# Value products issued four key steps at a time, with a ring of eight steps' exponentials

## The diff under test

In the first query group the value products of four steps are issued together, at every fourth step (steps 4, 8, ... 32), where before those of two steps were issued at every second. They now stand after both parts of the next step's scores, where they stood between the two. The exponentials of the first group go alternately into the old ring of four steps (`prob0`) and a second one of four (`prob1`), in an area that the feed-forward's tiles use later; an exponential waits for the products of eight steps before it rather than four. The second group goes on in twos, with `prob0` alone.

```diff
--- before.py
+++ after.py
@@ -203,6 +203,8 @@
         hid = cut(NFR * GN).rearrange("p (r n) -> p r n", r=NFR)
         hlo = cut(8 * SO, F16).rearrange("p (f n) -> p f n", f=8)
         hid1 = cut(NPAIR * 2 * P).rearrange("p (r f n) -> p r f n", r=NPAIR, f=2)
+        cut = area3()
+        prob1 = cut(PR * G0 * GN)
         on = sb("on", [P, KV0, SO])
         mneg = sb("mneg", [P, len(MT) + 2 * NH], F16)
         warm = sb("warm", [P, BANK], F16)
@@ -465,6 +467,14 @@
 
             last = exp_steps(c)[1]
             return sum(len(pieces(n)) for n in range(last)) + [p[0] for p in pieces(last)].index(c) + 1
+
+        PV_STEPS = 4
+
+        def prob_at(step):
+
+            if step >= SB:
+                return prob0, step % PR * STEP
+            return (prob0, prob1)[step // PR % 2], step % PR * STEP
 
         def exps_ending(step):
 
@@ -791,7 +801,8 @@
                         e.wait_ge(thr_done, THR_OPS)
                 e.wait_ge(exp_done, exp_count(step + 1))
                 for h in range(G0):
-                    last = MM(psum[QD * h:QD * h + QD, 7, 0:n], V0[:, kt, GJ[r][1], :], prob0[:, (step % PR) * STEP + h * n:(step % PR) * STEP + (h + 1) * n],
+                    ring, at = prob_at(step)
+                    last = MM(psum[QD * h:QD * h + QD, 7, 0:n], V0[:, kt, GJ[r][1], :], ring[:, at + h * n:at + (h + 1) * n],
                               start=(kt == 0), stop=(kt == NK - 1), tile_position=(0, QD * h))
                 last.then_inc(pv_done, 1)
 
@@ -878,11 +889,12 @@
                 else:
                     if step + 1 < NST:
                         scores0(step + 1, 0)
-                    if step >= 2 and step % 2 == 0:
-                        products(step - 2)
-                        products(step - 1)
                     if step + 1 < SB:
                         scores0(step + 1, 1)
+                    many = PV_STEPS if step <= SB else 2
+                    if step and step % many == 0:
+                        for n in range(step - many, step):
+                            products(n)
 
             def out0_early(g):
 
@@ -1346,13 +1358,15 @@
                 for c in exps_ending(step):
                     e.wait_ge(st_ready, piece_count(c))
                     if c < CHUNKS:
-                        at, cols = c * BANK % (PR * STEP), BANK
-                        before = exp_steps(c - PR * STEP // BANK)[1] if c >= PR * STEP // BANK else -1
+                        turn = PR * STEP // BANK
+                        ring, at, cols = (prob0, prob1)[c // turn % 2], c % turn * BANK, BANK
+                        before = exp_steps(c - 2 * turn)[1] if c >= 2 * turn else -1
                     else:
-                        at, cols, before = step % PR * STEP, G0 * group_size(step), step - PR
+                        ring, at = prob_at(step)
+                        cols, before = G0 * group_size(step), step - (2 * PR if step - SB < PR else PR)
                     if before >= 0:
                         e.wait_ge(pv_done, before + 1)
-                    act.activation(prob0[:, at:at + cols], bank(exp_bank(c))[:, 0:cols], ACT.Exp,
+                    act.activation(ring[:, at:at + cols], bank(exp_bank(c))[:, 0:cols], ACT.Exp,
                                    scale=float(D0) ** -0.5).then_inc(exp_done, 1)
```

## What the kernel has to compute

```python
q = (hidden_states @ Wq).reshape(b, s, 16, 16)     # k, v: 4 heads; rotary on the first 8 columns
scores = jnp.einsum('bhsd,bthd->bhst', q, k) * scale
attn = jax.nn.softmax(scores, axis=-1)
out = jnp.einsum('bhst,bthd->bshd', attn, v)
return out.reshape(b, s, 256) @ Wo
```

## Baseline

| what | value |
|---|---|
| median of 3 runs | 187.72 us (187.41 to 209.2) |
| the profiled execution, its own time | 187.46 us |
| its span, slowest core | 185.7 us |
| granted TensorE clock, all cores | 1.000 |
| PE busy (TensorE matmul) | 174.7 us, 94% |
| DVE (VectorE) / POOL (GpSimd) / ACT (ScalarE) busy | 145.1 / 113.2 / 106.8 us |
| chain that ended last, by engine | PE 46%, POOL 26%, DVE 19%, issue 6%, ACT 1% |

### Profiler output for the unedited kernel

How to read it: one execution, slowest core, us unless ns; L and a number is a source line. 1 busy time by engine, 2 the same in 40 slices (tenths; PEclk the granted TensorE clock), 3 DMA queues, 4 the chain that set the end, 5 groups by cost and what they waited for, 6 DMA issues and landing times.

```text
span 185.7 us, 4492 instructions; the slowest of 8 cores (184.3 to 185.7 us)
## 1 busy us (share of the span) xinstructions
PE 174.7 (94%) x1697; PEld 106.1 (57%) x1697; DVE 145.1 (78%) x302; ACT 106.8 (58%) x237; POOL 113.2 (61%) x129
## 2 busy tenths in 40 slices
PE   7989898999999999999999999999999999999793
PEld 2447652554545534445655555666546878798582
DVE  6579979968797866569788898649999969972663
ACT  2056769678888759868574923342416565455340
POOL 6378420099999999960543519897479856470100
DMA  5669999999300000000000000222100131000001
GB/s 161 176 154 280 228 394 295 306 323 283 54 0 4 0 0 4 0 2 4 0 4 0 5 0 0 46 36 35 18 0 4 28 55 23 0 0 4 0 0 57
DMA packets 13684, 13.83 MB, mean 74 GB/s; under 512 B 5632, under 2 KB 12000, under 8 KB 13408
## 3 DMA queue, kind: packets, MB, share of 16 engines
q1 hardware_dynamic: 12960, 13.03, 25.5%
q10 hardware_dynamic: 704, 0.52, 1.2%
HBM read 12.24 MB, written 0.26 MB: 67 GB/s over the span
## 4 chain that ended last, share of the span: by engine, by line
PE 46%; POOL 26%; DVE 19%; issue 6%; ACT 1%; POOLq 0%; DVEq 0%
PE psum L859 9%; POOL work L2022 7%; POOL t L2020 7%; PE psum L659 5%; POOL t L2024 5%; PE psum L975 5%; PE psum L826 3%; PE psum L794 3%; PE psum L944 3%; PE psum L962 3%; PE psum L781 2%; PE psum L913 2%; DVE mneg L1678 2%; POOL area L2029 2%; PE psum L735 2%
## 5 line engine op out<-in xcount | busy, mean ns | idle before, releaser
L1355 ACT ACTIVATE area<-psum 128x512 f32<-128x512 f32 x72 | 40.8, 598 | 11.1 <-PE psum L781 10.1
L1678 DVE TENSOR_REDUCE mneg<-psum 128x1 f16<-128x1024 f32 x31 | 36.9, 1220 | 9.5 <-PE psum L735 9.5
L781 PE MATMUL psum<-area 128*128 128x512 f16 (+3 forms) x96 | 26.8, 329 | 0.5 <-ACT area L1355 0.4
L794 PE MATMUL psum<-area 128*32 128x160 f32 (+1 forms) x512 | 22.5, 292 | 0.5 <-ACT area L1355 0.4
L735 PE MATMUL psum<-area 128*128 128x512 f16 x62 | 18.5, 381 | 0.2 <-DVE mneg L1602 0.2
L794 PEld LDWEIGHTS psum<-area 128*32 128x32 f32 x512 | 12.6, 109 | 9.8 <-issue 7.0
L2020 POOL TENSOR_SCALAR t<-area,thr 128x1408 f16<-128x1408 f32 (+2 forms) x4 | 12.1, 3035 | 9.7 <-DVE thr L1613 9.6
L2037 POOL TENSOR_TENSOR area<-area 128x512 f32<-128x512 f32 (+1 forms) x11 | 13.9, 1269 | 5.4 <-DVE area L1735 4.2
L781 PEld LDWEIGHTS psum<-area 128*128 128x128 f16 x96 | 9.0, 98 | 13.2 <-issue 3.8
L975 PE MATMUL psum<-wo_s,area 128*128 128x256 f32 x64 | 15.2, 382 | 0.0
L659 PE MATMUL psum<-warm 128*128 128x512 f16 x37 | 12.4, 471 | 1.1 <-POOL warm L1984 1.1
(11 more groups left out here) (159 smaller groups left out, 417.1 us busy)
## 6 DMA issues: line engine op xcount, KB each, us to landing
wq_s<-wq SPq DMA_DIRECT2D x1, 2048.0 KB, 12.1
area<-f1w SPq DMA_DIRECT2D x2, 1024.0 KB, 17.2
wo_s<-wo SPq DMA_DIRECT2D x1, 2048.0 KB, 22.7
area<-w SPq DMA_DIRECT2D x2, 704.0 KB, 6.2
area<-x_in SPq DMA_DIRECT2D x4, 256.0 KB, 7.3
area<-vals SPq DMA_DIRECT2D x32, 32.0 KB, 1.9
area<-w SPq DMA_DIRECT2D x1, 640.0 KB, 8.6
wk_s<-wk SPq DMA_DIRECT2D x1, 512.0 KB, 6.9
```

The lines of the kernel that those rows point to most:

```text
L781: MM(bank(exp_bank(c))[:, col:col + cols], KT[:, j, kt * P:(kt + 1) * P], q[:, first:first + cols], start=True, stop=True).then_inc(st_rea ...
L794: last = MM(psum[QD * h:QD * h + QD, 7, 0:n], V0[:, kt, GJ[r][1], :], prob0[:, (step % PR) * STEP + h * n:(step % PR) * STEP + (h + 1) * n ...
L1355: act.activation(prob0[:, at:at + cols], bank(exp_bank(c))[:, 0:cols], ACT.Exp, scale=float(D0) ** -0.5).then_inc(exp_done, 1)
L1678: dve.tensor_reduce(mneg[:, which:which + 1], psum[:, b:b + 2, :], AX.XY, ALU.max, negate=True).then_inc(max_done, 1)
```

## Timing with the edit

The edit cost 0.69% of the run time.

The changed kernel takes 188.85 us (median of four runs, 188.63 to 188.98) against 187.59 us: ratio 1.0069, 95% interval 1.0049 to 1.0089, so it is slower by about 1.3 us. One execution of the kernel before took 209.2 us, in a slow state of the chip, and is in no ratio.

A forecast was written before the change was run, and what follows sets the result against it. GpSimd's weight work until 80.58 us was taken to hold the first layer norm: of 2.5 us saved on TensorE, about 2.3 go into waiting and 0 to 0.4 reach the end, giving 187.4 us, range 186.2 to 188.6.

The forecast's parts named there:

- The saving on TensorE: First query group: eight fewer blocks of value products, about 0.31 us each, save at most 2.5 us of TensorE's time.
- The slack: First group's layer norm: statistics at 78.26 us, GpSimd busy until 80.58; about 2.3 us of the saving go into that wait.
- The strongest way to the other side: First group: longer blocks run VectorE dry, 0.6 us each; 4.8 less 2.3 us slack gives 190.2; slower by over 2%: 0.05.
- No time could be won: At the end: only 0 to 0.4 us arrive; faster by over 2% must pass GpSimd, which no row allows, chance 0.05.

## Afterwards

### Why the prediction was wrong

The prediction was 187.4 us, no change that matters, within 186.2 to 188.6 us; measured were 188.85 us against 187.59 us. That is still within 2%, but 0.25 us above the range, and the mechanism was not the one forecast. The changed kernel is slower by about 1.3 us because a block of four steps' products holds TensorE for 1.23 us at a time, and the engines that live on its scores, VectorE with the maxima and ScalarE with the exponentials, run dry behind it, while TensorE waits for them in the steps that have lost their products. That the grouping in fours is the cause is shown by the run in which it alone was put back to two steps: 187.39 us against 187.42 us, with the second ring and the new order of the scores left in. How much is due to the long block and how much to the steps left without products, no run separates.

**The saving on TensorE: too large, and the step that failed.** It was put at up to 2.5 us, from 9.8 us of idle time ahead of the weight loads and 32 blocks, and TensorE was to come up to 2.5 us earlier to the first group's layer norm. The idle time ahead of the loads did fall, by 2.7 us, but the loads overlap the matmuls in flight, and the products' matmuls themselves had been idle for only 0.5 us. The trace says what a merger is worth: two blocks of two take 2 x 0.68 = 1.36 us to the next start, one block of four 1.23 us, so 0.13 us, or about 1 us for eight, an estimate. TensorE's busy time up to the layer norm's statistics did fall by 1.00 us. But the prediction put the new waits of the engines for one another at nothing in its sum, and they outweigh the saving: TensorE's idle time in the same stretch rose from 0.54 to 3.86 us. VectorE's 16.9 busy us of 20 were read as room, though its work comes in maxima of 1.22 us and it had waited only 0.19 us behind a block. Instead of up to 2.5 us earlier, the statistics of the first group came 2.32 us later.

The Trainium skill, "Perfetto Trace Analysis", section "Matmuls", advises that independent groups of matmuls rotate through PSUM banks, so that one is emptied while the next is computed. The trace agrees in so far as the slots do rotate through two pairs, and before the change VectorE waited only 0.19 us behind a block of 0.68 us; behind a block of 1.23 us, as long as one maximum, the same two pairs left 0.44 us.

**Which engine.** The lag of the statistics, counted from the start of GpSimd's weight work, is 2.32 us. With VectorE's maxima halved in both kernels it is 1.04 us, with ScalarE's exponentials halved in both 1.72 us; with both halved in the changed kernel its statistics come after 40.01 us, earlier than in the kernel before with either one halved (40.41 and 41.03); the kernel before was not run with both, and 40.20 is an estimate for it. By this count VectorE's share is 1.28 us, ScalarE's 0.60, and the remaining 0.4 us belong to neither alone; with both halved they are gone as well, as far as that estimate holds. A slot moved ahead of the block took TensorE's waits for maxima from 2.3 to 0.4 us, but made the kernel slower, 189.29 us: VectorE then waited for denominators (3.8 us where it was 1.3) and TensorE for ScalarE (2.0 us where it was 1.0). So what stands directly behind the block does not decide it.

**The slack: mis-sized by half.** The prediction let GpSimd hide 2.3 us, the time from the first statistics at 78.26 us to GpSimd's becoming free at 80.58. At GpSimd that held: its power started only 0.19 us later. But GpSimd's wait is not the slack of the engine that brings the delay. TensorE carries its own order to the end: it turns the normalised rows 2.33 us late and waits for nothing there. What it had to spare were its own waits in the kernel before, 0.41 us for the second part of these rows and 0.38 us for VectorE in the FFN's first product; with these and a few tenths used up, it is 1.26 us late in that product, and the kernel 1.3 us slower. VectorE is late as well: a maximum and the late thresholds stand ahead of its normalised rows, which come 1.24 us late where its wait for GpSimd had been 1.03 us. In all nine kernels these rows come 44.62 us after the start of the weight work or 2.30 us after the statistics, whichever is later, within 0.02 us by the median of the cores; they go with the time (0.43 us late and 0.4 us slower with halved exponentials), but in the changed kernel the chain passes them by.

**The strongest way to the other side: the right mechanism, not weighed enough.** It named long blocks and a VectorE that runs dry, with 0.6 us lost at each of eight blocks, 2.3 us of slack and 190.2 us. The loss was 2.32 us, about 0.3 us a block, and the slack about 1.1 us, so both terms were twice too large, and the end came out at 188.85. The two errors partly cancel. The forecast gave this way no room: its range ended at 188.6 us.

**What held.** No time could be won: GpSimd's weight work sets the normalised rows at 44.62 us after its own start, and every kernel whose statistics came earlier than before, by up to 1.2 us, got none of that behind these rows. The 0.5 us that the kernels with halved maxima gain stem from an earlier start of the weight work.

### What to carry to other kernels

Where TensorE feeds two other engines through a few PSUM banks, the length of its runs of work for neither of them matters. Here, with maxima of 1.22 us, blocks of 0.68 us cost nothing at the end and blocks of 1.23 us made the kernel 1.3 us slower; no length between was run. Small blocks between the feeds fill time that would be waited out anyway. Idle time of the weight loads is not time of the matmuls: what a merger saves is read from start to start of the matmuls. Slack is counted in the waits of the engine that brings the delay, here TensorE's 0.41 and 0.38 us, not at the busiest engine that it meets.

### What the runs showed that was not expected

The eight cores agree in the time from the start of the weight work to the statistics within 0.03 us in all nine kernels, though their spans differ by up to 1.6 us (185.6 to 187.2 us in the changed kernel). Between the cores of one execution, differences of a tenth of a microsecond in such a stretch can therefore be read, where whole spans hide them. One execution of each kernel was profiled, so how far two executions of one kernel differ in it is not shown.
